# Attention logits of a graph network: blocks of edges taken through TensorE in pairs, form by form

## The chip, the cores and the metric

The kernel runs on one core of one Trainium2 chip. The time is device microseconds (us) of one execution; of the kernel before, three runs were timed. A core has a matrix engine (TensorE, PE in the rows; its weight loads are PEld), a vector engine (VectorE, DVE), a scalar engine (ScalarE, ACT), GpSimd (POOL) and SyncE (SP), each with a queue of its own, and 16 DMA engines. A result of TensorE goes to PSUM, which has eight banks of 128 partitions by 512 float32; the other engines carry it on from there.

## The reference

Four message passing layers run one after the other on a graph with 50000 nodes and 50000 edges (sorted by destination), 64 channels, everything float32. The third layer has two graph attention layers (GATv2) with 5 heads of 64 channels. The change lies in the first half of each of these two, the logits:

```python
xl = (x @ Wl + bl).reshape(n_nodes, H, C)
xr = (x @ Wr + br).reshape(n_nodes, H, C)
e = jax.nn.leaky_relu(xl[src] + xr[dst], NEG_SLOPE)
alpha = jnp.einsum('ehc,hc->eh', e, att)
m = jax.ops.segment_max(alpha, dst, num_segments=n_nodes)
a = jnp.exp(alpha - m[dst])
```

It is computed for every edge and, with source and destination the same node, for every node (the self loops that the reference appends). The softmax over the edges of a node and the weighted sum of messages follow in stages of their own.

## The kernel before

The kernel is a row of stages, each a program for all engines that ends in a barrier. The stage of logits, `attention_logits`, runs twice, for the first and the second attention layer (`g` 0 and 1; tiles are named `_l0` and `_l1`, in the rows `_l`). Its work is 98 blocks (`NB`) of `BLK` = 4 tiles of 128 edges or nodes. `blocks` writes the first 6 blocks out and the other 92 as a loop of 23 turns with 4 blocks in each; `staggered` does the same for SyncE, whose `then` part is 3 blocks late. The order on each engine is that in which the code is written.

One block goes through these steps:

- SyncE (`NearRows.load`) loads the block's relative node numbers (`relb`), the node rows near the block (`near`, four DMAs) and the part of far rows (`rest_d`); GpSimd (`NearRows.gather`) gathers the source rows with four indirect DMAs. Four ring places (`RINGS`) hold these tiles; a place is free when the block's `z_used` has been counted.
- VectorE (`NearRows.hot`) makes the selection matrices `hotT` out of `relb`, two tiles in turn.
- TensorE, `turn` (L1084 and L1090): 4 transposes of the gathered rows into the PSUM tile `zTp`, then 8 products of `near` with `hotT`, each with 64 columns of weights, that add the destination rows. The last counts `z_used`.
- VectorE, `take_rows` (L1980): copies `zTp` to `zT`. It waits for the turn, for the contraction two blocks ago (it read the same `zT`), and for the store of `zT` two blocks ago, which SyncE issues (`store_rows`, L1859, two DMAs to `hsT_d`).
- TensorE, `project_whole` (L1910): 6 products with 128 x 128 weights, 256 columns each, into three banks `tp`; `project_halves` (L1917): 4 products with 64 rows of weights, two at a time in the two halves of the array, into two more banks.
- ScalarE (L1955 and L1960): seven activations per block carry the five banks to `leak`, three of 512 columns and four of 256.
- TensorE, `contract` (L1893, L1895, L1898): 9 products with 32 columns of weights, four strips at a time, sum the channels into `alp`, one bank.
- VectorE, `take_logits` (L1973): `alp` to `logit`. ScalarE's queue stores it with 6 DMAs (`store_logits`, L1946) and issues them ahead of the block's activations.

TensorE's order in one turn is: turn of block n, whole projections of n-1, contraction of n-2, half projections of n-1. The eight banks are two `zTp`, five `tp`, one `alp`.

While the blocks run, VectorE also prepares the masks of the later softmax (`Scan.masks`) behind blocks 1 to 5. After its last load SyncE issues 20 DMAs (`early`, L1790) that fetch the logits of the first 88 blocks for the softmax, and behind them the last three stores of `zT`.

Of the kernel before, what the change touches and what calls it, by code (L numbers as in the profile page):

```python
# [21 lines left out]
F32 = mybir.dt.float32  # L22
BF16 = mybir.dt.bfloat16
I32 = mybir.dt.int32
ALU = mybir.AluOpType
# [1068 lines left out]

class NearTerms:
# [719 lines left out]
def attention_logits(nc, S, g):  # L1815
# [5 lines left out]
    with Phase(nc) as ctx:  # L1821
# [8 lines left out]
        z, zT, logit = sb("z", [P, BLK, P], RINGS), sb("zT", [P, BLK * P]), sb("logit", [P, BLK * P])  # L1830
# [17 lines left out]
        with nc.Block() as block:  # L1848
# [6 lines left out]
            def _(sp):  # L1855
# [15 lines left out]
                def early():  # L1871
                    sp.wait_ge(scans.s_masked, 1)
                    for k in range(2):
                        sp.wait_ge(al_out[k], 96 * (EARLY * SCAN_W // (BLK * P) // 2))
# [9 lines left out]
            def _(pe):  # L1884
                def contract(n, k):

                    pe.wait_ge(leak_ready, (NQ + 2) * (n + 1))
                    need(pe, logit_ready, n)
                    def strip(x):
                        return slice(x * STRIP, (x + 1) * STRIP)  # L1890

                    for q in range(3):
# [8 lines left out]
                def turn(n, u, i):  # L1901
                    need(pe, zT_ready, n - 1)
                    near.turn(pe, n, u, i, zTp[u % 2], gathered, BLK)

                def project_whole(n, k):
                    pe.wait_ge(zT_ready, n + 1)
                    for q in range(3):
                        need(pe, leak_ready, (NQ + 2) * (n - 1) + q + 1)
                        for side, left in enumerate((wcat, wswap)):
                            mm = nc.tensor.matmul(by_side(tp[q])[:, side], left[:, q, :], by_side(zT[k])[:, side], start=True, stop=True)  # L1910
                        mm.then_inc(t_ready, 1)

                def project_halves(n, k):
                    for q in range(2):
                        for side, left in enumerate((wcat, wswap)):
                            rows = SIDES[1 - side]
                            mm = nc.tensor.matmul(tp[3 + side][:, q * 2 * P:(q + 1) * 2 * P].rearrange("p (r e) -> p r e", e=P), left[rows, 3 + q, :],  # L1917
                                                  by_side(zT[k])[rows, side], start=True, stop=True)
                            if q == 1:
                                mm.then_inc(t_ready, 1)  # L1920

                def body(n, u, i):
# [10 lines left out]
                project_whole(NB - 1, 1)  # L1933
                contract(NB - 2, 0)
                project_halves(NB - 1, 1)
                contract(NB - 1, 1)

            @block.scalar
            def _(act):
                scans.load_nodes(act, S["dst_d"])  # L1940

                def store_logits(n, k):
                    act.wait_ge(logit_ready, n + 1)
                    for strip, row, at, rows, cols in STRIP_ROWS:
                        row += strip * STRIP
                        act.dma_start(S["al_d"][at:at + rows, ds(n * BLK * P + cols.start, cols.stop - cols.start)],  # L1946
                                      logit[k][row:row + rows, cols]).then_inc(al_out[k], 16)

                def body(n, u, i):
                    if has(n, 2):  # L1950
                        store_logits(n - 2, u % 2)
                    need(act, alp_ready, n - 1)
                    for q in range(3):
                        act.wait_ge(t_ready, NQ * n + q + 1)
                        nc.scalar.activation(leak[u % 2][:, q, :], tp[q][:, :], ACT.Relu, bias=bcat[:, 0, q:q + 1],  # L1955
                                             scale=1.0 - SLOPE).then_inc(leak_ready, 1)
                    for side in range(2):
                        act.wait_ge(t_ready, NQ * n + 4 + side)
                        for q in range(2):
                            nc.scalar.activation(by_side(leak[u % 2][:, 3 + q, :])[:, side], tp[3 + side][:, q * 2 * P:(q + 1) * 2 * P].rearrange("p (r e) -> p r e", e=P),  # L1960
                                                 ACT.Relu, bias=bcat[:, 0, 3 + q:4 + q], scale=1.0 - SLOPE).then_inc(leak_ready, 1)
                blocks(act, body)
                store_logits(NB - 2, 0)
                store_logits(NB - 1, 1)
# [758 lines left out]
```

## Time and profile before

| | us |
|---|---|
| median of 3 runs | 5612.38 |
| lowest and highest | 5608.13, 5617.12 |
| the profiled execution | 5608.45 |
| its span, first to last instruction | 5606.6 |
| busy in the span: PE, DVE, ACT, POOL | 4106.1, 3252.2, 3065.7, 3324.4 |
| mean granted TensorE clock, share of 2.4 GHz | 0.867 |

The page of the profile cuts the span into 40 slices of 140 us and gives the busy share of each engine in tenths. The first logits stage lies in slices 14 to 18 and the second in slices 24 to 29; the row of PE reads 9 in those that lie wholly inside them. A busy share tells that an engine has work, not that it is the bound: for that the waits of a stretch and the timeline of one block are read. A timeline row gives start, duration (of a merged group from its first start to its last end), engine, line of the code, operation, the tile written and the tiles read, and how many. SPq and ACTq are DMA issues by SyncE and ScalarE. A float32 product shows as two records on TensorE. Matmuls overlap in the array, so what a product costs is the distance to the next start, not its own duration.

### The profile page before, as it was taken

Reading aid. Unit: us, or ns where it says so; the run is one execution under the profiler, and the core shown is the slowest. Engines: PE = TensorE matmul, PEld = TensorE weight load, DVE = VectorE, ACT = ScalarE, POOL = GpSimd, SP = SyncE. Lnnn points to the kernel's source line nnn. Section 1 sums busy time; section 2 is a strip of 40 time slices with the busy share of each in tenths; the row PEclk is TensorE's granted clock in tenths of the full one; section 3 lists DMA queues with packets and bytes.
Section 4 is the critical chain, followed back from the end, with each engine's and each line's share of the span. In section 5 each row is a group of like instructions: output and inputs, shape, how many; then the busy total and the mean of one; then the engine's idle time right before and its main releaser. Section 6 shows DMA issues by size and latency. Waiting matters only on the chain. (4 is left out here: it accounts for less than half of the span.)

```text
span 5606.6 us, 125899 instructions
## 1 busy us (share of the span) xinstructions
PE 4106.1 (73%) x31967; PEld 3078.0 (55%) x31967; DVE 3252.2 (58%) x7180; ACT 3065.7 (55%) x7416; POOL 3324.4 (59%) x3341
## 2 busy tenths in 40 slices
PE   1079996499961999974997779999299894055574
PEld 1068886377751666643773256666177552055552
DVE  3934446688876333337878933333688798722266
ACT  0279996556655454533882235555188324755547
POOL 0876662377732655535877965554288687677720
PEclk6599997799985999986999989999599997577785
DMA  9466664766647555541334455555133334722224
GB/s 253 90 152 154 154 155 82 157 129 127 128 99 206 123 120 120 121 94 31 84 77 90 95 130 121 120 120 123 25 80 84 80 92 91 142 53 53 53 58 144
DMA packets 1392328, 618.39 MB, mean 110 GB/s; under 512 B 876801, under 2 KB 1351357, under 8 KB 1390426
## 3 DMA queue, kind: packets, MB, share of 16 engines
q1 hardware_dynamic: 1307692, 534.90, 40.5%
q0 software_dynamic: 63360, 65.01, 7.0%
q10 hardware_dynamic: 21140, 17.02, 1.1%
q8 instruction: 42, 0.69, 0.1%
q14 instruction: 94, 0.77, 0.0%
HBM read 379.93 MB, written 236.09 MB: 110 GB/s over the span
## 5 line engine op out<-in xcount | busy, mean ns | idle before, releaser
L933 ACT ACTIVATE hot_e<-iota_n,rel 128x256 f32<-128x256 f32 x1176 | 501.0, 500 | 426.6 <-PE part_e L946 420.7
L1980 DVE COPY zT_l<-zTp_l 128x512 f32<-128x512 f32 x196 | 135.5, 691 | 898.6 <-PE alp_l L1898 650.8
L963 DVE TENSOR_TENSOR acc<-acc,part_e 128x128 f32 x1176 | 335.7, 285 | 471.7 <-PE part_e L946 345.1
L1955 ACT ACTIVATE leak_l<-tp_l,bcat 128x512 f32<-128x512 f32 x588 | 372.1, 686 | 433.9 <-PE tp_l L1910 409.6
L946 PE MATMUL part_e<-z_e,hot_e 128*128 128x128 f32 x1568 | 280.8, 353 | 386.5 <-DVE acc L1677 187.0
L1049 POOL DMA_INDIRECT z_l<-h_d,src_i x392 | 384.8, 982 | 288.4 <-PE zTp_l L1090 192.2
L1049 POOL DMA_INDIRECT z_l<-g_d,src_i x392 | 384.4, 981 | 287.6 <-PE zTp_l L1090 191.4
L1960 ACT ACTIVATE leak_l<-tp_l,bcat 128x256 f32<-128x256 f32 x784 | 307.7, 476 | 347.3 <-PE tp_l L1917 345.5
L1049 POOL DMA_INDIRECT z_e<-h_d,src_i x392 | 387.1, 987 | 185.2 <-issue 96.4
L946 PEld LDWEIGHTS part_e<-z_e,hot_e 128*128 128x128 f32 x1568 | 258.6, 258 | 408.6 <-DVE acc L1677 187.3
L1185 POOL DMA_INDIRECT z_e<-h_d,row_of_e x392 | 386.9, 987 | 124.7 <-issue 109.5
L1650 POOL DMA_INDIRECT z_e<-h_d,src_i x392 | 370.5, 945 | 139.9 <-issue 89.3
L946 PE MATMUL part_e<-m_e,hot_e 128*128 128x128 f32 x3136 | 393.6, 279 | 38.1 <-ACT hot_e L937 27.5
L946 PEld LDWEIGHTS part_m<-m_m,hot_m 128*128 128x128 f32 x3136 | 365.1, 192 | 87.7 <-DVE acc L963 80.6
L946 PEld LDWEIGHTS part_e<-m_e,hot_e 128*128 128x128 f32 x3136 | 372.7, 193 | 68.3 <-DVE acc L963 51.2
L946 PE MATMUL part_m<-m_m,hot_m 128*128 128x128 f32 x3136 | 402.4, 281 | 2.4 <-DVE acc L963 1.1
L933 ACT ACTIVATE hot_m<-iota_n,rel 128x256 f32<-128x256 f32 x784 | 334.3, 497 | 108.8 <-PE part_m L946 107.3
L1910 PE MATMUL tp_l<-zT_l,wcat 128*128 128x256 f32 x1176 | 372.4, 398 | 13.2 <-DVE zT_l L1980 13.2
L1910 PE MATMUL tp_l<-zT_l,wswap_l 128*128 128x256 f32 x1176 | 351.3, 380 | 0.0
L2254 DVE TENSOR_TENSOR prod_m<-xl_m,al 128x640 f32<-128x640 f32 x392 | 304.8, 819 | 37.3 <-PE xl_m L2215 13.7
L2477 DVE TENSOR_TENSOR prod_a<-xl_a,wself_a 128x640 f32<-128x640 f32 x392 | 303.6, 814 | 30.8 <-PE xl_a L2371 29.3
L937 ACT ACTIVATE hot_e<-hot_e 128x1024 f32<-128x1024 f32 x294 | 310.8, 1057 | 9.3
(416 smaller groups left out, 11088.9 us busy)
## 6 DMA issues: line engine op xcount, KB each, us to landing
m_d<-m_m SPq DMA_DIRECT2D x196, 138.0 KB
h_d<-h SPq DMA_DIRECT2D x56, 448.0 KB
relb_e<-rel_d SPq DMA_DIRECT2D x196, 128.0 KB
near_e<-h_d SPq DMA_DIRECT2D x392, 64.0 KB
near_e<-g_d SPq DMA_DIRECT2D x392, 64.0 KB
relb_l<-rel_d SPq DMA_DIRECT2D x196, 128.0 KB, 3.5
near_l<-h_d SPq DMA_DIRECT2D x392, 64.0 KB
z_l<-rest_d SPq DMA_DIRECT2D x196, 128.0 KB
```

The costliest lines, as they stand in the source:

```text
L933: ins = self.nc.scalar.activation(self.hots[k][:, t, :], self.S["iota_n"][:, :], ACT.Abs, scale=-1.0, bias=self.S["rel"][:, ds(n * BLK + t ...
L937: self.nc.scalar.activation(self.hots[k][:, :, :], self.hots[k][:, :, :], ACT.Relu, scale=-1.0, bias=1.0).then_inc(self.hot_ready, 1)
L946: mm = self.nc.tensor.matmul(self.parts[t // 2][:, t % 2, w, :], self.hots[k][:, t, w * P:(w + 1) * P], m[:, t, :], start=True, stop=True)
L963: ins = self.nc.vector.tensor_tensor(x, x, part[:, t % 2, :, 0:x.shape[2]], ALU.add)
L1049: self.nc.gpsimd.indirect_dma_start(out=self.z[n % RINGS][:, t, SIDES[t % 2]], out_offset=None, in_=self.table[0:(TILES + 1) * P, :], in_o ...
L1185: self.nc.gpsimd.indirect_dma_start(out=self.z[n % RINGS][:, t, :], out_offset=None, in_=self.source[:, :], in_offset=bass.IndirectOffsetO ...
L1650: nc.gpsimd.indirect_dma_start(out=z[k][:, t, 0:C], out_offset=None, in_=S["h_d"][0:(TILES + 1) * P, :], in_offset=bass.IndirectOffsetOnAx ...
L1910: mm = nc.tensor.matmul(by_side(tp[q])[:, side], left[:, q, :], by_side(zT[k])[:, side], start=True, stop=True)
L1955: nc.scalar.activation(leak[u % 2][:, q, :], tp[q][:, :], ACT.Relu, bias=bcat[:, 0, q:q + 1], scale=1.0 - SLOPE).then_inc(leak_ready, 1)
L1960: nc.scalar.activation(by_side(leak[u % 2][:, 3 + q, :])[:, side], tp[3 + side][:, q * 2 * P:(q + 1) * 2 * P].rearrange("p (r e) -> p r e" ...
L2254: nc.vector.tensor_tensor(heads[:, 2 * q:2 * q + 2], xl[slot(u, q)][:, :, 0:HC].rearrange("p t (h c) -> p t h c", h=H), wide(al[:, ds(n * ...
L2477: nc.vector.tensor_tensor(prod[k][:, 2 * q:2 * q + 2, :].rearrange("p t (h c) -> p t h c", h=H), xl[slot(u, q)][:, :, 0:HC].rearrange("p t ...
```

## The change

Only the logits stage changes. TensorE takes two blocks at once (`body` does nothing for even blocks): both turns, with the transposes of both ahead of the `near` products of both (`turn_two`), the half projections of both, the whole projections of both, the contractions of both. No block overlaps the next pair on TensorE any longer. The projections share four banks in turn and there are two `alp` banks. ScalarE takes half projections first, then the whole ones, for both blocks, and issues six stores for a pair, each with both blocks' columns. VectorE makes both `hotT`, takes both logits of the pair before, then copies both `zTp`.

```diff
+    def turn_two(self, pe, n, u, i, zTp, gathered):
+        ident, two = self.S["ident"], ((0, u - 1), (1, u))
+        for x, v in two:
+            pe.wait_ge(gathered[v % RINGS], 16 * BLK * (i + v // RINGS + 1))
+            self.arrived(pe, v, i)
+            for t in range(BLK):
+                self.nc.tensor.matmul(zTp[x][:, t * P:(t + 1) * P], self.z[v % RINGS][:, t, :], ident[:, :], start=(t == 0), stop=False, is_transpose=True, skip_group_check=True)
+        for x, v in two:
+            pe.wait_ge(self.hotT_ready, n + x)
...
+            mm.then_inc(self.z_used, 1)
-        tp = [ctx.enter_context(nc.psum_tensor(f"tp_{name}_{q}", [P, BLK * P], F32)) for q in range(NQ)]
-        alp = ctx.enter_context(nc.psum_tensor(f"alp_{name}", [P, BLK * P], F32))
+        tp = [ctx.enter_context(nc.psum_tensor(f"tp_{name}_{q}", [P, BLK * P], F32)) for q in range(4)]
+        alps = [ctx.enter_context(nc.psum_tensor(f"alp_{name}_{k}", [P, BLK * P], F32)) for k in range(2)]
-                    turn(n, u, i)
-                    if has(n, 1):
-                        project_whole(n - 1, (u + 1) % 2)
-                    if has(n, 2):
-                        contract(n - 2, u % 2)
-                    if has(n, 1):
-                        project_halves(n - 1, (u + 1) % 2)
+                    before = 7 * (n - 1)
+                    need(pe, zT_ready, n - 1)
+                    near.turn_two(pe, n, u, i, zTp, gathered)
+                    need(pe, leak_ready, before)
+                    halves(n - 1, 0)
+                    halves(n, 1)
+                    whole(0, [before + 2, before + 4, before + 6])
+                    whole(1, [before + 8, before + 9, before + 10])
+                    contract(n - 1, 0, before + 11)
+                    contract(n, 1, before + 14)
...
+                        store_logits(n - 3, (u // 2 + 1) % 2)
+                    before = 5 * (n - 1)
+                    take_halves(n - 1, 0, before)
+                    take_halves(n, 1, before + 2)
+                    take_whole(0, before + 4)
+                    take_whole(1, before + 7)
...
+                    if u % 2:
+                        if has(n, 2):
+                            take_logits(n - 3, u - 3, i)
+                            take_logits(n - 2, u - 2, i)
                         take_rows(n - 1, u - 1, i)
+                        take_rows(n, u, i)
```

The numbers in `whole` and `contract` are counts of drained activations: the first whole projection of a pair waits for the two activations that emptied the bank it writes.

On TensorE, before, in the blocks written out behind the contraction of block 1: the half projections of block 2, then the turn of block 3, then the whole projections of block 2.

```order
L1917 MATMUL tp_l_3<-zT_l_1,wcat 128x256
L1917 MATMUL tp_l_4<-zT_l_1,wswap_l_0 128x256
L1917 MATMUL tp_l_3<-zT_l_1,wcat 128x256
L1917 MATMUL tp_l_4<-zT_l_1,wswap_l_0 128x256
L1084 MATMUL zTp_l_1<-ident,z_l_3 128x128 x4
L1090 MATMUL zTp_l_1<-hotT_l_1,near_l_3 64x128 x8
L1910 MATMUL tp_l_0<-zT_l_0,wcat 128x2x128
```

Each row group of one form is followed at once by one of another form. The same place of the changed program (its transposes are L1102, its `near` products L1108, its half projections L1908, its whole ones L1918):

```order
L1102 MATMUL zTp_l_0<-ident,z_l_2 128x128 x4
L1102 MATMUL zTp_l_1<-ident,z_l_3 128x128 x4
L1108 MATMUL zTp_l_0<-hotT_l_0,near_l_2 64x128 x8
L1108 MATMUL zTp_l_1<-hotT_l_1,near_l_3 64x128 x8
L1908 MATMUL tp_l_0<-zT_l_0,wcat 128x256
L1908 MATMUL tp_l_1<-zT_l_0,wswap_l_0 128x256
L1908 MATMUL tp_l_0<-zT_l_0,wcat 128x256
L1908 MATMUL tp_l_1<-zT_l_0,wswap_l_0 128x256
L1908 MATMUL tp_l_2<-zT_l_1,wcat 128x256
```

Rows of one form now stand together for two blocks, and the half projections read `zT` of the pair that was turned directly ahead of them, where before the products behind a turn read the block before it.

On ScalarE, before, a block's six stores (of `logit`) and the activations behind them:

```order
L1946 DMA al_d<-logit_l_0 2x512
L1946 DMA al_d<-logit_l_0 2x256
L1946 DMA al_d<-logit_l_0 2x512
L1946 DMA al_d<-logit_l_0 2x256
L1946 DMA al_d<-logit_l_0 4x512
L1946 DMA al_d<-logit_l_0 10x512
L1955 ACTIVATE leak_l_0<-tp_l_0,bcat 128x512
```

The next six follow after seven activations. And changed, a pair's:

```order
L1963 DMA al_d<-logit_l_0 2x1024
L1963 DMA al_d<-logit_l_0 2x2x256
L1963 DMA al_d<-logit_l_0 2x1024
L1963 DMA al_d<-logit_l_0 2x2x256
L1963 DMA al_d<-logit_l_0 4x1024
L1963 DMA al_d<-logit_l_0 10x1024
L1970 ACTIVATE leak_l_0<-tp_l_0,bcat 128x2x128 x2
```

There are half as many stores, each of twice the columns, and behind them stand the activations of the half projections.

## Rows read from the trace of the kernel before

**Rows 1.** Busy time by window: steady stretch, then both logits stages; clock after POOL.

```profile
2000.00:2200.00 200.00, 200.00 (x1684) 139.28 (x1683) 62.04 (x116) 100.13 (x203) 109.62 (x117) 1.00 0.52 120
...
1797.00:2500.00 703.00, 679.70 (x5684) 473.37 (x5684) 231.17 (x402) 340.14 (x687) 369.71 (x376) 0.99 0.51 120
3257.00:3957.00 700.00, 680.01 (x5684) 473.66 (x5684) 231.04 (x402) 340.28 (x686) 369.32 (x376) 0.99 0.51 120
```

**Rows 2.** Waits, 2000 to 2200: total us, times, longest.

```profile
PEld zTp_l L1090 <- issue: 4.9, 29, 0.2
```

**Rows 3.** Timeline of one block, TensorE: start, us, engine, line, tiles, count.

```profile
2107.64 0.66 PE L1084 MATMUL zTp_l<-ident,z_l 128*128 128x128 f32 x4
...
2108.23 1.09 PE L1090 MATMUL zTp_l<-hotT_l,near_l 128*64 128x128 f32 x16
...
2109.26 0.70 PE L1910 MATMUL tp_l<-zT_l,wcat 128*128 128x256 f32 x2
...
2111.52 0.59 PE L1910 MATMUL tp_l<-zT_l,wswap_l 128*128 128x256 f32 x2
...
2112.04 0.63 PE L1893 MATMUL alp_l<-leak_l,acat 128*32 128x512 f32 x3
...
2112.50 0.60 PE L1893 MATMUL alp_l<-leak_l,acat 128*32 128x512 f32 x3
...
2113.14 0.39 PE L1898 MATMUL alp_l<-leak_l,acat 128*32 128x256 f32 x3
...
2113.48 0.48 PE L1917 MATMUL tp_l<-zT_l,wcat 64*128 64x256 f32 x1
...
2114.23 0.38 PE L1917 MATMUL tp_l<-zT_l,wcat 64*128 64x256 f32 x1
...
2114.54 0.66 PE L1084 MATMUL zTp_l<-ident,z_l 128*128 128x128 f32 x4
```

**Rows 4.** Timeline of the same block, other engines and queues.

```profile
2107.48 0.74 DVE L1973 TENSOR_SCALAR logit_l<-alp_l,lin_b 128x512 f32<-128x512 f32 x1
...
2107.74 1.29 SPq L1859 DMA_DIRECT2D hsT_d<-zT_l  x2
2107.74 0.84 ACT L1960 ACTIVATE leak_l<-tp_l,bcat 128x256 f32<-128x256 f32 x2 [1.80 <-PE tp_l L1917]
...
2108.40 0.24 ACTq L1946 DMA_DIRECT2D al_d<-logit_l  x1
...
2109.21 1.65 ACTq L1946 DMA_DIRECT2D al_d<-logit_l  x4
...
2110.99 1.85 ACT L1955 ACTIVATE leak_l<-tp_l,bcat 128x512 f32<-128x512 f32 x3 [1.68 <-PE tp_l L1910]
...
2113.72 0.69 DVE L1980 COPY zT_l<-zTp_l 128x512 f32<-128x512 f32 x1 [4.71 <-PE alp_l L1898]
```

**Rows 5.** Timeline of the first stage's start, TensorE.

```profile
1801.92 1.08 PE L1084 MATMUL zTp_l<-ident,z_l 128*128 128x128 f32 x4 [150.87 <-DMA z_l<-rest_d]
...
1802.93 1.98 PE L1090 MATMUL zTp_l<-hotT_l,near_l 128*64 128x128 f32 x16
...
1804.84 0.91 PE L1084 MATMUL zTp_l<-ident,z_l 128*128 128x128 f32 x4
```

**Rows 6.** Timeline of the first stage's end: copies, early loads, last logits.

```profile
2451.71 0.69 DVE L1980 COPY zT_l<-zTp_l 128x512 f32<-128x512 f32 x1 [4.81 <-PE alp_l L1898]
...
2454.16 7.95 SPq L1790 DMA_DIRECT2D acc<-al_d  x20
...
2479.84 0.69 DVE L1980 COPY zT_l<-zTp_l 128x512 f32<-128x512 f32 x1 [12.99 <-DMA hsT_d<-zT_l]
...
2480.58 1.22 PE L1910 MATMUL tp_l<-zT_l,wcat 128*128 128x256 f32 x2 [7.35 <-DVE zT_l L1980]
...
2485.37 0.63 PE L1893 MATMUL alp_l<-leak_l,acat 128*32 128x512 f32 x3
...
2491.15 0.75 DVE L1973 TENSOR_SCALAR logit_l<-alp_l,lin_b 128x512 f32<-128x512 f32 x1 [3.47 <-PE alp_l L1898]
```

More of the change, by code:

```diff
@@ L1092, in turn @@
         mm.then_inc(self.z_used, 1)
+    def turn_two(self, pe, n, u, i, zTp, gathered):
[7 more added lines that the diff above has]
+            pe.wait_ge(self.hotT_ready, n + x)
+            for w in range(WIN):
+                for t in range(BLK):
+                    cols = slice(t * P, (t + 1) * P)
+                    mm = self.nc.tensor.matmul(zTp[x][SIDES[1 - t % 2], cols], self.near[v % RINGS][:, t, w, :], self.hotT[v % 2][:, w, cols], start=False,
+                                               stop=(w == WIN - 1), skip_group_check=True)
+            mm.then_inc(self.z_used, 1)
 class NearTerms:
@@ L1884, in _, with halves, whole, strip @@
             def _(pe):
[L1885 to L1890, printed above, removed]
+                def halves(n, k):
+                    pe.wait_ge(zT_ready, n + 1)
+                    for q in range(2):
+                        for side, left in enumerate((wcat, wswap)):
+                            rows = SIDES[1 - side]
+                            mm = nc.tensor.matmul(tp[2 * k + side][:, q * 2 * P:(q + 1) * 2 * P].rearrange("p (r e) -> p r e", e=P), left[rows, 3 + q, :],
+                                                  by_side(zT[k])[rows, side], start=True, stop=True)
+                            if q == 1:
+                                mm.then_inc(t_ready, 1)
+                def whole(k, drained):
+                    for q in range(3):
+                        bank = tp[(3 * k + q) % 4]
+                        pe.wait_ge(leak_ready, drained[q])
+                        for side, left in enumerate((wcat, wswap)):
+                            mm = nc.tensor.matmul(by_side(bank)[:, side], left[:, q, :], by_side(zT[k])[:, side], start=True, stop=True)
+                        mm.then_inc(t_ready, 1)
+                def strip(x):
+                    return slice(x * STRIP, (x + 1) * STRIP)
+                def contract(n, k, drained):
+                    alp = alps[k]
+                    pe.wait_ge(leak_ready, drained)
+                    need(pe, logit_ready, n - 1)
                     for q in range(3):
@@ L1899, in contract, with body @@
                     mm.then_inc(alp_ready, 1)
-                def turn(n, u, i):
+                def body(n, u, i):
+                    if u % 2 == 0:
+                        return
+                    before = 7 * (n - 1)
                     need(pe, zT_ready, n - 1)
[L1903 to L1922, printed above, removed]
-                    turn(n, u, i)
-                    if has(n, 1):
-                        project_whole(n - 1, (u + 1) % 2)
-                    if has(n, 2):
-                        contract(n - 2, u % 2)
-                    if has(n, 1):
-                        project_halves(n - 1, (u + 1) % 2)
+                    near.turn_two(pe, n, u, i, zTp, gathered)
[6 more added lines that the diff above has]
+                    contract(n, 1, before + 14)
                 pe.wait_ge(swapped, 64)
@@ L1932, in _ @@
                 blocks(pe, body)
[L1933 to L1936, printed above, removed]
             @block.scalar
@@ new lines, in take_halves @@
+                def take_halves(n, k, ready):
+                    need(act, alp_ready, n - 1)
+                    for side in range(2):
+                        act.wait_ge(t_ready, ready + side + 1)
+                        for q in range(2):
+                            nc.scalar.activation(by_side(leak[k][:, 3 + q, :])[:, side], tp[2 * k + side][:, q * 2 * P:(q + 1) * 2 * P].rearrange("p (r e) -> p r e", e=P),
+                                                 ACT.Relu, bias=bcat[:, 0, 3 + q:4 + q], scale=1.0 - SLOPE).then_inc(leak_ready, 1)
@@ L1949, in body, with take_whole @@
+                def take_whole(k, ready):
+                    for q in range(3):
+                        act.wait_ge(t_ready, ready + q + 1)
+                        nc.scalar.activation(leak[k][:, q, :], tp[(3 * k + q) % 4][:, :], ACT.Relu, bias=bcat[:, 0, q:q + 1],
+                                             scale=1.0 - SLOPE).then_inc(leak_ready, 1)
                 def body(n, u, i):
+                    if u % 2 == 0:
+                        return
                     if has(n, 2):
-                        store_logits(n - 2, u % 2)
@@ L1952, in body @@
[L1952 to L1961, printed above, removed]
+                        store_logits(n - 3, (u // 2 + 1) % 2)
```

32 lines of the change are left out of this document (14 added, 18 removed).

## The prediction, made before the changed kernel ran

> **What bounds the kernel now.** I read the busy time by window first, then the waits of a steady stretch, then the timeline of one block. In the steady 200 us TensorE is busy 200.00 at granted clock 1.00, which is 2.4 GHz, while VectorE has 62, ScalarE 100 and GpSimd 110; the two logits stages are alike, 679.7 and 680.0 us of TensorE [rows 1]. So in these stages TensorE is the bound. A recorded matmul lasts longer than it holds the array, so "busy" hides the gaps. I take them from start to start [rows 3]:
>
> - turn to near products 2107.64 to 2108.23, 0.59; near to whole projections 1.03; whole to contraction (2112.04) 2.78; contraction to halves (2113.48) 1.44; halves to the next turn (2114.54) 1.06. One block is 6.90 us.
> - Inside a form, 256 columns cost 0.43 us: the whole projections need 2109.26 to 2111.52, 2.26, for five steps, of which 0.10 is the first one's lead. Six make 2.59. The contraction's two groups of 512 columns cost 0.43 each and its two of 256 cost 0.21 each (2112.50 to 2113.14 is one of either, 0.64), 1.28. The halves step by 0.21, four times 0.85. The near products' 16 records of 0.27 fill 1.09, so they step by 0.055, 0.87. The transposes' four records of 0.27 fill 0.66; less the lead that is 0.43.
> - Sum 6.02. The other 0.88 lies at five changes of form, 0.18 each. That these are no waits for data is seen at turn to near, where no wait stands in the code: 4.9 us in 29 times, "issue" [rows 2], and the start distance still has 0.16 over the 0.43.
>
> TensorE loses its cover once: at the end of the stage it waits 7.35 us for the copy of block 97 at 2479.84, which waits for a store of `zT` that SyncE issues behind 20 early loads from 2454.16 on [rows 6].
>
> **The change, part by part.**
>
> *Form by form for two blocks.* A pair has the stream of two blocks and one set of five changes: 2 x 6.02 + 0.88 = 12.92 us, where two blocks took 13.80. Three of the five changes (near to halves, halves to whole, contraction to turn) are pairs of forms that never met before. I take 0.18 for each; the five known ones lie between 0.16 and 0.21.
>
> On this the Trainium skill ("TensorEngine Tiling (Array Packing)", Key Properties) says that changing the tiling mode, not merely the tile, drains TensorE. By that rule the gap belongs to the change of shape and goes with it; the trace agrees with 0.16 us where no wait stands. By the opposite reading, gaps made by the waits at each group, none would go.
>
> *The copy of `zT` comes onto the path.* Before, a turned block had the projections and contraction of older blocks to cover its copy. Now the halves of block 0 of the pair follow the near products of block 1. Count from the start of the first near products: their records end at 1.09; VectorE starts 0.19 after the records it waited for (contraction ends 2113.14 + 0.39, copy at 2113.72) [rows 3, 4], so 1.28; the copy takes 0.69, TensorE starts 0.05 after it (2480.53 to 2480.58) [rows 6]: 2.02. Uncovered, the halves would start at 0.87 + 1.03 = 1.90. So 0.12 is waited; bounds 0 and 0.3. The second copy ends at 2.15 + 0.19 + 0.69, and its halves start at 2.02 + 0.85, 0.2 before it: I count 0.05. VectorE is free for both: the pair's last logit is over (contraction start + 1.44 + 0.2 + 0.74) before the near products' first end.
>
> *Four banks in turn.* The first whole projection writes the bank that two half activations must have emptied. ScalarE starts on a block's halves at 2107.74, which is 1.16 after their start on TensorE (2113.48 less one block of 6.90), two activations take 0.84 [rows 3, 4], the hand-over 0.05 more: 2.05. The halves' stream ends at 2 x 0.85 + 0.21 = 1.91. So 0.14 is waited. All later banks are in time: ScalarE works at 0.365 per half (0.84 - 0.48) and 0.58 per whole one (1.85 for three), 6.4 us for 14 where TensorE's stream from the halves to the contraction is 7; the last activation ends about 0.4 before the second contraction needs it.
>
> *Six stores for a pair.* Before, six took 2108.40 to 2110.86, 0.41 apart, and only then ScalarE's next activation ran (2110.99) [rows 4]. Now they start 0.18 after the second logit (2108.22 to 2108.40 before), that is 1.44 + 0.2 + 0.74 + 0.18 = 2.56 after the second contraction's start, and leave ScalarE free at 5.15. The next half activations are wanted 1.44 + 0.43 + 0.59 + 2.02 + 1.16 = 5.64 after it. So 0.5 us of slack, if a store of twice the columns costs the queue what one cost. Bounds for one store: 0.24, its own record, and 0.65, what SyncE needs for one store of `zT`, 64 rows in pieces of 128 columns (1.29 for two) [rows 4]. The nearest rows are the present 0.41 and the 20 early loads, each of whole rows of 2048 columns, at 7.95 / 20 = 0.40 [rows 6]; so I take 0.41.
>
> Here a rule speaks against the change. The Trainium skill ("Perfetto Trace Analysis", DMA Instruction — HWDGE) has the sequencer held until all descriptors of a DMA are generated. By it twice the pieces hold ScalarE longer; the row of one store, 0.24 inside a spacing of 0.41, leaves room for some of this only. It is the rival below.
>
> *Everything else.* Stores of `zT`, loads and gathers keep their number and go at no cost, hidden behind TensorE: GpSimd's 110 in 200 us [rows 1] is 7.6 for a pair of 13.2, and the ring holds the next pair while one is worked on.
>
> **Sum.** A pair is 12.92 + 0.12 + 0.05 + 0.14 = 13.23, taken as 13.2 us. Per stage:
>
> - Start: before, the second block's turn began at 1804.84, 2.92 after the first [rows 5]. Now the near products wait for it: 2.92 + 0.9, near products at the low clock 1.98, hand-over and copy 0.8: halves at 6.6. The mask work that VectorE does behind block 2 delays `hotT` of block 3 and the copies once, which I estimate at 0.6. Together 7.2.
> - Copy of block 94, the one whose store precedes the early loads: 7.2 + 47 x 13.2 - 0.8 = 626.8 after the first turn. Before: 2451.71 - 1801.92 = 649.8 [rows 5, 6]. Gain 23.0.
> - From there the early loads set the copy of block 97 again, 28.1 later in both. TensorE now waits some 13 us there and not 7.35, which costs only what lies behind: before 11.3 us to the last logit (2491.15). Now 0.74 copy, 1.06 halves, 5.4 whole projections of two blocks, 1.28 + 1.6 contractions to the logit, and 1.8 for the lower clock after the idling (before, 2480.58 to 2485.37 took 2.0 more than the usual 2.78 [rows 6]): 11.9. Loss 0.6.
>
> 22.4 per stage, twice 44.8. The profiled execution took 5608.45, so 5563.7; it is 4 under the median of 5612.38, so I forecast **5565 us**. One tenth of a us in the pair is 94 x 0.1 = 9.4 us.
>
> **The rivals.**
>
> - *The waits vanish.* The copy and the bank are in time, 12.92 per pair: 5565 - 94 x 0.28 = 5539. For: the estimates of 0.12 and 0.14 are as small as the scatter of the rows. Against: both hand-overs use latencies measured here.
> - *The new changes of form or the waits are dearer*, 0.2 to 0.4 more per pair: 5584 to 5603. For: three unseen changes, and a wait that is met late also delays the weight load behind it.
> - *The gaps belong to the waits, not to the form.* Then a pair stays at 13.80 with the small waits, 5621, no change. Against: the 0.16 without a wait [rows 2, 3].
> - *The stores hold ScalarE, slower than before.* At 0.65 per store six take 3.9 instead of 2.46, 1.44 more, of which 0.5 is slack: the halves' activations come 0.94 late, and TensorE waits that long at the first whole projection, each pair: 14.1, 5650. It decides from 0.58 per store (a pair of 13.7, where the gain is used up). For: each store has twice the pieces. Against: the early loads, 0.40 each with far more data [rows 6].
>
> **How the numbers follow.** My forecast (a pair of 13.0 to 13.4, 5546 to 5584) gets 0.55, the vanished waits 0.13, the dearer ones 0.16, the unchanged case 0.07, the stores 0.09. This kernel's runs tell about 0.2% (11 us) from no change, so faster is below 5601: 0.55 + 0.13 + most of 0.16, 0.83; same 0.08; slower 0.09. The range for 8 in 10 is 5538 to 5604: it leaves out the two last cases and a little below.
>
> **What would show it.** In the changed profile, at a steady pair: start distance of 13.2 (12.9 if no waits, 13.8 if the gaps stayed); transposes to near 1.02, near to halves 2.0, halves to whole 2.05, whole to contraction 5.4, contractions to turn 2.7. The waits should name VectorE `zT` ahead of the halves and ScalarE `leak` ahead of the first whole projection, a few tenths each. ScalarE's stores should be 0.4 apart. At the end TensorE should wait 12 to 14 us for block 97's copy. Spacings of the stores near 0.6, a granted clock below 1.00 in the steady stretch, or long waits for `near` or the gathers would prove me wrong.

## The result, and the profile after

| | before | after |
|---|---|---|
| median (lowest to highest), us | 5616.39 (5608.13 to 5622.01), 8 runs | 5571.17 (5564.21 to 5574.15), 8 runs |
| the profiled execution | 5608.45 | 5576.27 |
| its span | 5606.6 | 5574.5 |
| busy in the span: PE, DVE, ACT, POOL | 4106.1, 3252.2, 3065.7, 3324.4 | 4034.2, 3266.4, 3045.9, 3349.8 |

The ratio is 0.9919, 95% interval 0.9908 to 0.993: the changed kernel is faster by 45 us, 0.8%: little, and clear of the noise. In its names the transposes are L1102, the `near` products L1108, the half projections L1908, the whole ones L1918, the contraction L1929 and L1934; VectorE takes the logits in L2000 and copies in L2007, ScalarE activates halves in L1970 and whole banks in L1976 and issues stores in L1963, SyncE stores `zT` in L1877 and issues the early loads in L1808.

The busy time by window of after, the steady stretch and then a window of 680 us over each of the two stages:

```profile
2000.00:2200.00 200.00, 197.79 (x1749) 152.66 (x1748) 66.97 (x120) 102.13 (x215) 118.63 (x122) 1.00 0.53 125
1800.00:2480.00 680.00, 646.68 (x5684) 497.76 (x5684) 240.03 (x402) 329.72 (x686) 381.69 (x376) 0.98 0.53 124
3240.00:3920.00 680.00, 647.42 (x5684) 498.37 (x5684) 240.13 (x402) 329.84 (x686) 382.33 (x376) 0.98 0.53 124
```

Against [rows 1], TensorE shows 1749 matmuls in the 200 us where it showed 1684, with 2.2 us open where none was. It gets through more of them and stands open a little more often. The two stages hold the same 5684 matmuls with 33 us less of busy time each.

One pair on TensorE, from its timeline (start, us, engine, line, tiles, count), which answers to the block in [rows 3]:

```profile
2101.36 1.97 PE L1108 MATMUL zTp_l<-hotT_l,near_l 128*64 128x128 f32 x32
2103.43 0.45 PE L1908 MATMUL tp_l<-zT_l,wcat 64*128 64x256 f32 x1
...
2105.46 0.70 PE L1918 MATMUL tp_l<-zT_l,wcat 128*128 128x256 f32 x2
...
2110.84 0.63 PE L1929 MATMUL alp_l<-leak_l,acat 128*32 128x512 f32 x3
...
2113.57 1.09 PE L1102 MATMUL zTp_l<-ident,z_l 128*128 128x128 f32 x8
2114.59 1.97 PE L1108 MATMUL zTp_l<-hotT_l,near_l 128*64 128x128 f32 x32
...
2116.68 0.45 PE L1908 MATMUL tp_l<-zT_l,wcat 64*128 64x256 f32 x1
```

From halves to halves it is 13.25 us, and 13.24 in the mean of the pairs around. The parts are 2.03 for the halves, 5.38 for the whole projections, 2.73 for the contractions, 1.02 for the transposes and 2.07 to 2.09 for the `near` products with what is waited behind them. What the other engines do beside it answers to [rows 4]:

```profile
2101.38 2.32 ACTq L1963 DMA_DIRECT2D al_d<-logit_l  x6
2102.59 1.47 DVE L2007 COPY zT_l<-zTp_l 128x512 f32<-128x512 f32 x2 [1.38 <-PE zTp_l L1108]
...
2104.57 3.03 ACT L1970 ACTIVATE leak_l<-tp_l,bcat 128x256 f32<-128x256 f32 x8 [6.17 <-PE tp_l L1908]
```

The copies stand between the `near` products and the halves. The first one ends at 2103.28 (2102.59 + 0.69), beside the last records of the `near` products, and the halves start 0.15 behind it; that distance is the same in all 45 pairs from 1850 to 2440. The six stores leave ScalarE at 2103.70, 0.87 us before its next activation. The waits from 1900 to 2300 (total us, times, longest) show both predicted waits, but only that of the bank with its releaser:

```profile
PEld tp_l L1918 <- ACT leak_l L1970: 13.0, 30, 0.4
...
PEld tp_l L1908 <- issue: 9.9, 30, 0.3
```

The weight loads ahead of the first whole projection wait for a half activation, 0.4 us each time, most of it beside matmuls that still run. Those ahead of the halves wait too, 0.3 each, and the view gives no releaser for them; the timeline shows the copy of `zT` there.

The end of the first stage, which answers to [rows 6]:

```profile
2433.64 1.45 DVE L2007 COPY zT_l<-zTp_l 128x512 f32<-128x512 f32 x2 [1.40 <-PE zTp_l L1108]
...
2436.09 7.75 SPq L1808 DMA_DIRECT2D acc<-al_d  x20
...
2461.22 0.69 DVE L2007 COPY zT_l<-zTp_l 128x512 f32<-128x512 f32 x1 [13.66 <-DMA hsT_d<-zT_l]
...
2461.97 0.79 PE L1908 MATMUL tp_l<-zT_l,wcat 64*128 64x256 f32 x1 [13.12 <-DVE zT_l L2007]
...
2473.71 0.75 DVE L2000 TENSOR_SCALAR logit_l<-alp_l,lin_b 128x512 f32<-128x512 f32 x1 [0.54 <-PE alp_l L1934]
```

TensorE stands 13.12 us for the copy of block 97, where it stood 7.35.

In what follows I use the length of a stage, from its first transpose to its last logit. In after the first stage begins with these rows, the first transposes and, behind the first copy, the first halves:

```profile
1805.25 1.08 PE L1102 MATMUL zTp_l<-ident,z_l 128*128 128x128 f32 x4 [150.74 <-DMA z_l<-rest_d]
...
1812.15 0.48 PE L1908 MATMUL tp_l<-zT_l,wcat 64*128 64x256 f32 x1
```

In before it is 689.2 us for the first stage (1801.92 to 2491.15) and 688.1 for the second; in after 668.5 (1805.25 to 2473.71) and 668.5. The gain is 20.8 and 19.6, together 40.4.

### The profile page after: what moved, and what is told of

Read it like the earlier page. It is cut to its first block and busy times, and to the rows that moved or that the text cites. A ratio compares the mean times of both kernels' runs of the same rounds, so it can differ in the third digit from the quotient of the medians.

```text
span 5574.5 us, 124417 instructions
## 1 busy us (share of the span) xinstructions
PE 4034.2 (72%) x31967; PEld 3125.1 (56%) x31967; DVE 3266.4 (59%) x7180; ACT 3045.9 (55%) x7416; POOL 3349.8 (60%) x3341
## 5 line engine op out<-in xcount | busy, mean ns | idle before, releaser
L1970 ACT ACTIVATE leak_l<-tp_l,bcat 128x256 f32<-128x256 f32 x784 | 297.2, 490 | 724.0 <-PE tp_l L1908 724.0
L1049 POOL DMA_INDIRECT z_l<-h_d,src_i x392 | 396.8, 1012 | 258.1 <-PE zTp_l L1108 149.8
L1049 POOL DMA_INDIRECT z_l<-g_d,src_i x392 | 397.5, 1014 | 256.5 <-PE zTp_l L1108 148.1
L2000 DVE TENSOR_SCALAR logit_l<-alp_l,lin_b 128x512 f32<-128x512 f32 x196 | 146.8, 750 | 682.3 <-PE alp_l L1934 682.3
L1976 ACT ACTIVATE leak_l<-tp_l,bcat 128x512 f32<-128x512 f32 x588 | 377.8, 718 | 37.1 <-PE tp_l L1918 36.8
L1918 PE MATMUL tp_l<-zT_l,wcat 128*128 128x256 f32 x1176 | 361.9, 389 | 3.3
L1918 PE MATMUL tp_l<-zT_l,wswap_l 128*128 128x256 f32 x1176 | 351.2, 380 | 0.0
```

The lines of the kernel that those rows point to most:

```text
L1049: self.nc.gpsimd.indirect_dma_start(out=self.z[n % RINGS][:, t, SIDES[t % 2]], out_offset=None, in_=self.table[0:(TILES + 1) * P, :], in_o ...
L1918: mm = nc.tensor.matmul(by_side(bank)[:, side], left[:, q, :], by_side(zT[k])[:, side], start=True, stop=True)
L1970: nc.scalar.activation(by_side(leak[k][:, 3 + q, :])[:, side], tp[2 * k + side][:, q * 2 * P:(q + 1) * 2 * P].rearrange("p (r e) -> p r e" ...
L1976: nc.scalar.activation(leak[k][:, q, :], tp[(3 * k + q) % 4][:, :], ACT.Relu, bias=bcat[:, 0, q:q + 1], scale=1.0 - SLOPE).then_inc(leak_r ...
```

## The experiments

Each was timed against the kernel before. Four ran beside 15 executions of it (median 5612.68), the last three beside 13 (median 5611.95). Beside after the kernel before had a median of 5616.39, so a difference of an experiment from after carries some 4 us of doubt. Where it matters I also give the difference of the two gains, each over the kernel before that ran beside it, and the lengths of the stages, which say most.

| kernel | median (range), us | ratio, 95% interval | pair, us | stages, us |
|---|---|---|---|---|
| after | 5571.17 (5564.21 to 5574.15) | 0.9919 (0.9908 to 0.993) | 13.24 | 668.5, 668.5 |
| turns apart | 5578.9 (5573.18 to 5581.41) | 0.9941 (0.9924 to 0.9957) | 13.39 | 673.2, 672.8 |
| stores by block | 5631.0 (5627.6 to 5636.12) | 1.0034 (1.0022 to 1.0047) | 13.90 | 699.0, 697.3 |
| early loads later | 5537.44 (5536.78 to 5545.35) | 0.9867 (0.9851 to 0.9884) | 13.24 | 652.6, 652.2 |
| pair stores alone | 5612.72 (5606.74 to 5619.34) | 1.0 (0.9991 to 1.001) | 2 x 6.90 | 691.0, 688.7 |
| contraction put off | 5520.81 (5518.4 to 5523.64) | 0.9838 (0.9821 to 0.9854) | 12.93 | 642.4, 642.2 |
| the same, whole first | 5522.76 (5519.58 to 5525.95) | 0.9841 (0.9824 to 0.9857) | 12.95 | 641.9, 644.1 |
| before, early loads later | 5599.14 (5594.05 to 5603.12) | 0.9973 (0.9964 to 0.9983) | 2 x 6.90 | 682.3, 683.0 |

### Turns apart: what a change of form costs

The pair's transposes and `near` products are taken block by block again; the rest stays paired. It was meant to tell gaps at changes of form from gaps at waits.

```diff
@@ turn_two
             for t in range(BLK):
                 self.nc.tensor.matmul(zTp[x][:, t * P:(t + 1) * P], ... is_transpose=True, skip_group_check=True)
-        for x, v in two:
             pe.wait_ge
...
```

> The changed kernel, but TensorE takes the transposes and near products of the first block of a pair and then those of the second, so two changes of form per pair come back and nothing else moves. Theory A (each change of form costs 0.17 us): the near-to-transposes and transposes-to-near gaps add 0.34 us to a pair, the copy of the first block is ready earlier and gives 0.1 back, so a pair takes 13.47 instead of 13.24 and the kernel about 22 us more than the changed one, near 5593. Rival B (the gaps belong to the waits between groups, not to the form): the number of waits is the same, no change or up to 0.15 us less per pair, 5557 to 5571.

Measured: 5578.9, 7.7 us above after (11 by the gains), and a pair of 13.39. TensorE's timeline at the place:

```profile
2111.24 0.66 PE L1102 MATMUL zTp_l<-ident,z_l 128*128 128x128 f32 x4
...
2111.83 1.09 PE L1107 MATMUL zTp_l<-hotT_l,near_l 128*64 128x128 f32 x16
...
2112.85 0.65 PE L1102 MATMUL zTp_l<-ident,z_l 128*128 128x128 f32 x4
...
2113.44 1.09 PE L1107 MATMUL zTp_l<-hotT_l,near_l 128*64 128x128 f32 x16
2114.46 0.18 PEld L1907 LDWEIGHTS tp_l<-zT_l,wcat 64*128 64x128 f32 x1 [0.17 <-issue]
```

One turn takes 1.61 us: 0.43 and 0.87 of stream as worked out from [rows 3], and 0.31 for its two changes of form. From the last `near` products to the halves it is 1.02, with no copy waited for, since the first block's copy is done early. In after the same distance is 2.07 for two blocks' products, which is 1.02 + 0.87 + 0.18: so 0.18 us is the price of the copy on the path. The two changes more cost 0.31 and the copy's wait goes, 0.18; the sum is +0.13, and 0.03 more lie between halves and whole projections (2.06 for 2.03), which makes the +0.15 of the pair. The stages are 4.7 and 4.3 us longer and not 47 times 0.15, 7 us, mostly because the first halves start sooner, 5.5 us behind the first transpose and not 6.9 (5.3 and 6.3 in the second stage). Theory A had the changes right and had the copy's wait go only in part; B, by which changes of form cost nothing, falls.

The trace of after says the same of waits. Between the `near` products of its two blocks a semaphore is waited for, with no change of form, and the 32 records of both fill 1.97 us, the step of 0.055 throughout. A wait that is met in time costs nothing there.

### Stores by block: when ScalarE's queue decides

Two sets of six stores for a pair, in the place of one set of twice the columns, in the same place ahead of the activations.

```diff
@@ store_logits
-                    act.wait_ge(logit_ready, a + 2)
-                    to = S["al_d"][:, ds(a * BLK * P, 2 * BLK * P)].rearrange("r (b e) -> r b e", b=2)
-                    for strip, row, at, rows, cols in STRIP_ROWS:
-                        row += strip * STRIP
-                        act.dma_start(to[at:at + rows, :, cols], logit[k][row:row + rows, :, cols]).then_inc(al_out[k], 16)
+                    for b in range(2):
+                        act.wait_ge(logit_ready, a + b + 1)
+                        to = S["al_d"][:, ds((a + b) * BLK * P, BLK * P)]
+                        for strip, row, at, rows, cols in STRIP_ROWS:
+                            row += strip * STRIP
+                            act.dma_start(to[at:at + rows, cols], logit[k][row:row + rows, b, cols]).then_inc(al_out[k], 16)
```

> The changed kernel, but the logits are stored block by block as before: twelve stores per pair on ScalarE's queue. Theory A: in the changed profile the six stores end 0.87 us before the first half activation; twelve at 0.41 start 1.2 us earlier and end about 0.6 us after the time that activation is wanted, TensorE's first whole projection waits that much longer, a pair takes 13.9, 61 us more than the changed kernel, near 5632 and slower than the kernel before. Rival B (the stores lie beside other work whatever their number): within 5 us of the changed kernel's 5571.

Measured: 5631.0, slower than the kernel before, with a pair of 13.90. The timeline of ScalarE, its queue and the first whole projection:

```profile
2099.82 4.90 ACTq L1964 DMA_DIRECT2D al_d<-logit_l  x12
...
2104.84 3.03 ACT L1971 ACTIVATE leak_l<-tp_l,bcat 128x256 f32<-128x256 f32 x8 [6.83 <-PE tp_l L1908]
2105.73 0.30 PEld L1918 LDWEIGHTS tp_l<-zT_l,wcat 128*128 128x128 f32 x2 [1.07 <-ACT leak_l L1971]
2105.73 0.70 PE L1918 MATMUL tp_l<-zT_l,wcat 128*128 128x256 f32 x2 [0.67 <-ACT leak_l L1971]
```

Twelve stores hold the queue for 4.90, on average 0.42 apart. The activations start 0.12 after the last, 1.78 behind the halves' start (2103.06) and not 1.14, and TensorE stands 0.67 at the first whole projection, in each of the 28 pairs from 1900 to 2300. The whole of the pairs' gain hangs on these six stores less: theory A, and it is the mechanism of the fourth rival with another cause.

### Pair stores alone: are fewer stores worth anything by themselves

The kernel before, with the logits stored by pairs and nothing else changed.

```diff
@@ the queue of ScalarE
-                    if has(n, 2):
-                        store_logits(n - 2, u % 2)
+                    if has(n, 2) and u % 2:
+                        store_logits(n - 3, (u // 2 + 1) % 2)
...
```

> The kernel before with one part of the change alone: logits kept and stored by pairs, six stores per two blocks; TensorE's order is the old one. Theory A (TensorE's form changes are the gain, the stores only had to stay out of the way): no change, 5616 within 6 us, a block stays at 6.90 us. Rival B (fewer stores and small transfers are a part of the gain): 10 us or more faster, a block below 6.85.

Measured: 5612.72, ratio 1.0 (0.9991 to 1.001), and the half activations of two blocks stand at 2106.13 and 2113.03, 6.90 apart, as before. The row of ScalarE's queue:

```profile
2099.79 0.24 ACTq L1947 DMA_DIRECT2D al_d<-logit_l  x1
...
2100.19 0.26 ACTq L1947 DMA_DIRECT2D al_d<-logit_l  x1
```

A store of twice the columns has the 0.40 spacing of a single one. As long as ScalarE has slack, half as many of them bring nothing.

### Early loads later: the wait at the end of the stage

The changed kernel with SyncE's 20 early loads one store later.

```diff
@@ staggered
-    if between is not None:
-        between()
     for n in range(NB - lag, NB):
+        if between is not None and n == NB - lag + ahead:
+            between()
         then(n, n)
@@ the row of SyncE
-                staggered(sp, RINGS - 1, load, store, early)
+                staggered(sp, RINGS - 1, load, store, early, 1)
```

> The changed kernel, but the 20 early loads of the logits stand one store of zT later on SyncE's queue, behind the store of block 95. Theory A (TensorE's 14 us of waiting for the copy of block 97 is on the path and comes from that store alone): the wait goes, the stage's end is then set by the last stores behind the early loads, about 14 us earlier in each stage, 28 us less in all, near 5543. Rival B (the early loads' landing sets the end anyway, since the softmax waits for them): 0 to 5 us less.

Measured: 5537.44, 34 us below after (30 by the gains). The end of the first stage:

```profile
2436.26 2.73 SPq L1877 DMA_DIRECT2D hsT_d<-zT_l  x4
2439.11 7.88 SPq L1808 DMA_DIRECT2D acc<-al_d  x20
...
2448.63 1.47 DVE L2007 COPY zT_l<-zTp_l 128x512 f32<-128x512 f32 x2 [1.38 <-PE zTp_l L1108]
```

The stores of blocks 94 and 95 now stand ahead of the loads, and the last pair's copies run at once, 13.23 after the pair before them. The stages shrink by 15.8 and 16.3, 32 us together. Theory A held, with a few us more than its 28.

### The same edit in the kernel before

The same lines, in the kernel before (there the loads stand behind the store of block 95 too).

> The kernel before, with the 20 early loads one store later in SyncE's row, behind the store of block 95 and ahead of that of block 96: the copy of block 97 no longer waits for them. Theory A (the wait of 7.4 us for this copy and the 2.0 us of the lower clock behind it are on the path, in each stage): 2 x 9.4 = 19 us less, about 5594. So the wait was worth 19 us in the kernel before and 33 us in the changed one, and 14 us of what the pairs bring is given back there. Theory B (the phase behind waits for the early loads, so that nothing comes of it): 5612, no change.

Measured: 5599.14, 13 us less and not 19. The stages shrink by 6.9 and 5.1. The copy of block 97 stands at 2473.43 with no wait for a store, but the last two logits of the stage wait for something else, the stores of the logits of two blocks ago:

```profile
2473.43 0.69 DVE L1980 COPY zT_l<-zTp_l 128x512 f32<-128x512 f32 x1 [5.44 <-issue]
2474.04 0.74 DVE L1973 TENSOR_SCALAR logit_l<-alp_l,lin_b 128x512 f32<-128x512 f32 x1
2478.86 0.75 DVE L1973 TENSOR_SCALAR logit_l<-alp_l,lin_b 128x512 f32<-128x512 f32 x1 [4.08 <-DMA al_d<-logit_l]
2485.18 0.75 DVE L1973 TENSOR_SCALAR logit_l<-alp_l,lin_b 128x512 f32<-128x512 f32 x1 [5.57 <-DMA al_d<-logit_l]
```

They are issued by another queue, ScalarE's, yet they land late. The counts that the DMAs give to their semaphore tell when. In the steady part the last count of a block's stores arrives 2 to 3 us after the last of them was issued. The stores of block 94 were issued up to 2470.20 and those of block 95 up to 2477.05, and their last counts arrived 8.6 and 8.0 us later. From 2473 to 2480 the DMA engines are 0.73 busy, 0.52 in the steady part, and with no gathers and no `near` rows left to fetch it must be mostly the data of the 20 loads that moves; that it is these loads that hold the stores up is inferred from this, not tried by itself. TensorE's granted clock stays at 1.00 from 2466 to 2486, where in before it was 0.53 from 2480 to 2485. So theory A was right that the wait was on the path, and wrong that nothing stood behind it. The wait at the end is worth 12 us in the stages of before and 32 in those of after. With the loads one store later the pairs gain 62 us (5599 to 5537), and 17 of them are lost in the kernel as it was changed.

### The contraction put off: both waits at once

Left over in a pair are the copy's 0.18 us and the bank's wait. Here each pair's contraction stands behind the next pair's `near` products, so that the copies run beside it. There are four `zT` tiles, which also frees block 97's copy from the stores behind the early loads, and one logit tile, whose stores stand behind the activations. The version "whole first" also swaps halves and whole projections.

```diff
@@ TensorE's row
-                    halves(n - 1, 0)
-                    halves(n, 1)
-                    whole(0, [before + 2, before + 4, before + 6])
-                    whole(1, [before + 8, before + 9, before + 10])
-                    contract(n - 1, 0, before + 11)
-                    contract(n, 1, before + 14)
+                    if has(n, 2):
+                        contract(n - 3, u - 3, 0, before -3)
+                        contract(n - 2, u - 2, 1, before)
...
+                    halves(u - 1, 0, before)
...
+                    halves(u, 1, before)
+                    whole(u - 1, 0, [before + 2, before + 4, before + 6])
+                    whole(u, 1, [before + 8, before + 9, before + 10])
```

> The pair's contraction is put off: it stands behind the near products of the next pair, so that the two copies of zT run while TensorE contracts (order turn, near, contraction of the pair before, halves, whole). There are four zT tiles, each with its own count of stores, so the copy of block 97 waits only for the store of block 93; there is one logit tile for a pair, and the stores of a pair stand behind the activations of the next one. Theory A (the copy and the stores of the tail are what is left to gain, the banks' 0.14 us stay): the 0.18 us ahead of the halves goes, a pair takes about 13.05, 94 x 0.18 = 17 us; TensorE no longer waits at the end of the stage for a store behind the early loads, 33 us as in the version with later early loads (5537 to 5544); together about 5521, from 5512 to 5530. Theory B (the two new neighbours of forms, near to contraction and contraction to halves, cost more than the ones they replace, or another wait takes the copy's place): the pair stays at 13.24, about 5538.

> As the version with the contraction put off, but with the whole projections ahead of the half ones (order turn, near, contraction of the pair before, whole, halves). ScalarE's three activations of whole banks are dearer, 0.62 each, but TensorE needs 0.86 for two quarters of a bank pair, so no bank is waited for. Theory A: both the copy's wait and the banks' wait are gone, a pair takes 12.92 to 12.95 us; 94 x 0.3 = 28 us below the version with later early loads, about 5510 (5500 to 5520). Theory B (the banks' wait only moves, to the first half projections, behind the whole ones): a pair at 13.05 or more, the same time as the other order, about 5521. Theory C (another wait or a dearer change of form): 5538 or more.

Measured: 5520.81 and 5522.76. TensorE's timeline of the first:

```profile
2104.55 1.04 PE L1102 MATMUL zTp_l<-ident,z_l 128*128 128x128 f32 x8
2105.51 1.97 PE L1108 MATMUL zTp_l<-hotT_l,near_l 128*64 128x128 f32 x32
2107.41 0.63 PE L1928 MATMUL alp_l<-leak_l,acat 128*32 128x512 f32 x3
...
2110.14 0.48 PE L1907 MATMUL tp_l<-zT_l,wcat 64*128 64x256 f32 x1
...
2112.19 0.70 PE L1917 MATMUL tp_l<-zT_l,wcat 128*128 128x256 f32 x2
...
2117.48 1.04 PE L1102 MATMUL zTp_l<-ident,z_l 128*128 128x128 f32 x8
```

and of the one with the whole projections first:

```profile
2105.62 1.09 PE L1102 MATMUL zTp_l<-ident,z_l 128*128 128x128 f32 x8
2106.64 1.97 PE L1108 MATMUL zTp_l<-hotT_l,near_l 128*64 128x128 f32 x32
2108.54 0.63 PE L1928 MATMUL alp_l<-leak_l,acat 128*32 128x512 f32 x3
...
2111.26 0.70 PE L1917 MATMUL tp_l<-zT_l,wcat 128*128 128x256 f32 x2
...
2116.64 0.48 PE L1907 MATMUL tp_l<-zT_l,wcat 64*128 64x256 f32 x1
...
2118.57 1.09 PE L1102 MATMUL zTp_l<-ident,z_l 128*128 128x128 f32 x8
```

Less the stream of 12.04 for two blocks, the second has five gaps: 0.16, 0.16, 0.16, 0.20 and 0.23. That is 0.91, a pair of 12.95, within 0.03 of the 12.92 that the prediction's rows gave. No copy and no bank is waited for, though the view of waits seems to name one:

```profile
PEld tp_l L1907 <- ACT leak_l L1979: 10.3, 31, 0.3
```

The first halves need the banks that the pair's fourth whole activation leaves. It ended at 2115.71, 0.93 before they start at 2116.64; the view names the fifth, which happened to end just ahead of them.

The first keeps the bank's wait: its halves take 2.05 to the whole projections, 0.12 more than the 1.93 that the halves take in the other order. But it has a pair of 12.93 too, below the 13.05 expected. What it saves instead stands where the whole projections are followed by the transposes, both of the shape 128\*128: 5.29 where whole projections to contraction took 5.38 in after, and 0.96 from transposes to `near` products where it was 1.02. The gap without a change of shape is 0.11 where whole projections to contraction has 0.20. The change of shape behind it, from transposes to `near` products, is cheaper too, 0.10 where it had 0.16. So to enter and leave the transposes costs 0.21 with one change of shape and 0.33 with two (0.17 and 0.16, in after).

Theory A gave the time of the first, 5521, by two misses that cancel: its pair is 0.12 shorter than expected, and its stage's end is longer. In the second only the end missed, and it is 13 us above its 5510 and outside its range of 5500 to 5520. The end of the first stage (waits from 2425 to 2456) of the version with halves first, and VectorE's timeline:

```profile
DVE logit_l L2002 <- DMA al_d<-logit_l: 13.4, 2, 8.7
```

```profile
2430.08 1.47 DVE L2009 COPY zT_l<-zTp_l 128x512 f32<-128x512 f32 x2 [7.08 <-PE zTp_l L1108]
2440.20 1.41 DVE L2002 TENSOR_SCALAR logit_l<-alp_l,lin_b 128x512 f32<-128x512 f32 x2 [8.65 <-DMA al_d<-logit_l]
2446.39 1.41 DVE L2002 TENSOR_SCALAR logit_l<-alp_l,lin_b 128x512 f32<-128x512 f32 x2 [4.77 <-DMA al_d<-logit_l]
```

ScalarE's queue issues the stores of the logits taken at 2440.20, and of the last ones behind them, twelve in all:

```profile
2441.78 7.88 ACTq L1966 DMA_DIRECT2D al_d<-logit_l  x12
```

From the last pair's copies to the last logit it is 17.0 us (2430.08 to 2446.39 + 0.7); in the version with later early loads it is 11.1 (2448.63 to 2459.72). The first wait, 8.65, is the one of the experiment before, met again: the stores of the pair before were issued up to 2430.31, and their last count arrived 9.9 us later, around the early loads again. The second, 4.77, is not. It waits for stores that are issued only from 2441.78 on, after the late logits, and whose last count arrives 2.5 us after the sixth of them; with one logit tile this whole way stands between one pair's logits and the next. That a second logit tile would remove both was not tried. Both versions beat both kernels of the case: the first by 50 us against after (46 by the gains) and by 91 against before.

## Why the prediction was right, point by point

- **The time.** Forecast 5565, measured 5571.17, a gain of 45.2 us where the sum gave 44.8 (the 5565 itself lay 47.4 under the median of then). Part of that agreement is luck. The profiled execution of after gained 32.2 on that of before, and its two stages gained 40.4, not the 44.8 of the sum. The other 8.2 us lie outside the stages: 3.3 before the first, 1.8 between them, 3.1 behind the second, in code that the change doesn't touch. Single executions scatter by 10 to 14 us, which is as much as 0.1 us in each pair.
- **The pair.** 13.23 forecast, 13.24 measured. The stream of 12.04 and five changes at 0.88 are borne out by the version with whole projections first, 12.95 with neither wait, and by the turns apart, 0.31 for two changes more. The third rival (the gaps belong to the waits) falls with both. The rule of the Trainium skill ("TensorEngine Tiling (Array Packing)", Key Properties) that a change of the tiling mode drains TensorE agrees in part. Most changes of shape cost 0.15 to 0.23 us. But 0.11 is lost where the shape stays, and the change behind that costs 0.10, so not all of a gap goes with the shape.
- **The copy on the path.** Forecast 0.12 for the first and 0.05 for the second copy; measured 0.18 and nothing, since the second block's halves start in the step of the others. That the sum came out right is luck. The copy starts 1.23 behind the first `near` product and not 1.28, and the halves 0.15 behind its end and not 0.05, which was read at the stage's end.
- **The bank.** Forecast 0.14; halves to whole projections took 2.03 where 1.93 is what they take with another neighbour, so 0.10 to 0.12.
- **The stores.** Forecast 0.41 each and 0.5 of slack; measured 0.40 to 0.41 and 0.87. The start of the stores was counted 0.08 late (2.56 and not 2.48 behind the second contraction). Then the last record ends at 4.80, while I counted to the next activation in before, 5.15; that starts 0.12 behind the last record when the queue decides (twelve stores), so the slack that compares with my 0.5 is 0.75. The fourth rival's mechanism is real and decides where its cause is there: twelve stores made 13.90. Its cause, dearer stores for twice the pieces, was not. From the Trainium skill's rule ("Perfetto Trace Analysis", DMA Instruction — HWDGE), that the sequencer is held until the descriptors are made, I had drawn a longer hold for twice the pieces. It did not come: 0.40 for one block's columns and for two.
- **The start.** Halves 6.9 behind the first transpose, forecast 6.6. The copy of block 94 stands at 628.4 and not 626.8. The 0.04 by which 13.24 exceeds the 13.2 of the sum make 1.9 in 47 pairs, and the start 0.3; the 0.6 that I put for the work on the masks did not show, since the 47 pairs from the first halves (1812.15) to those of block 94 (2434.48) take 13.24 each.
- **The end.** The copy of block 97 is 27.6 later, forecast 28.1. TensorE waits 13.1, forecast "some 13". From there to the last logit 12.5, forecast 11.9, with the granted clock at 0.50 (1.2 GHz) from 2461.5 to 2466. So a stage gained 21.4 to the copy of block 94, 0.5 from there to that of block 97, and lost 1.2 behind it: 20.8 where 22.4 was forecast. That the wait is on the path is shown by the later early loads, which took 32 us off the stages of after and 12 off those of before. The prediction counted the loss at the end as 0.6 a stage, because it compared two ends that both wait. Compared with ends that don't, the changed kernel loses 10 us a stage more than before did: the pairs bring TensorE to the end sooner, and there it waits for a transfer that they don't hasten.

## What to carry to other kernels

Where the bound engine changes between kinds of work, take the start distances of one period, subtract the stream, and share what is left among the changes. Grouping by form gains that share for each change that goes (here five of ten, 0.88 us), less the hand-overs that lose their cover (0.32). Count then what each queue ahead of the bound engine may take, since the 0.56 us that a pair gained was undone by six more DMA issues of 0.4. And look at the stage's end, where a gain in the steady part turns into waiting for a transfer whose time is set elsewhere.

## What the runs showed that was not expected

- A gap remains on TensorE between two kinds of work of the same shape, 0.11 us (whole projections to transposes). The change of shape that follows it costs 0.10, where the other changes cost 0.15 to 0.23.
- Stores that another queue issues land late around the 20 loads of SyncE. Their last count came 8.0 to 9.9 us after the last issue, 2 to 3 in the steady part. With the early loads one store later in the kernel before, two logits waited 4.08 and 5.57 us for it, and with one logit tile for pairs one waited 8.65. In the changed kernel with two logit tiles for pairs no logit waited for such a store.
- Storing both blocks' columns with one DMA costs the queue the same 0.4 us as one block's.
